# A state-space mixer's pair loop: intra-chunk products of both halves in one run, carries around the convolution

**Profile.** How to read it: one execution, slowest core, us unless ns; L and a number is a source line. 1 busy time by engine, 2 the same in 40 slices (tenths; PEclk the granted TensorE clock), 3 DMA queues, 4 the chain that set the end, 5 groups by cost and what they waited for, 6 DMA issues and landing times.

```text
span 1732.4 us, 31795 instructions
## 1 busy us (share of the span) xinstructions
PE 1677.2 (97%) x9960; PEld 1381.8 (80%) x9960; DVE 1401.4 (81%) x2307; ACT 1173.0 (68%) x2438; POOL 873.8 (50%) x650
## 2 busy tenths in 40 slices
PE   6889999999999999999999999999999999999978
PEld 6678878888788887888788887888878888788867
DVE  7779985799849997599966998489984999859984
ACT  3268872788638885488836887278863788458870
POOL 2236661467505664167623666057651666326663
PEclk9999999999999999999999999999999999999999
DMA  3333220322112221222113222033212222123213
GB/s 111 120 131 104 80 67 14 134 92 91 48 73 92 81 81 39 98 82 96 52 37 122 86 92 64 21 114 104 81 45 90 82 85 69 37 98 104 68 50 121
DMA packets 78665, 141.00 MB, mean 81 GB/s; under 512 B 18320, under 2 KB 20368, under 8 KB 77328
## 3 DMA queue, kind: packets, MB, share of 16 engines
q1 hardware_dynamic: 78480, 138.73, 24.9%
HBM read 132.41 MB, written 6.30 MB: 80 GB/s over the span
## 4 chain that ended last, share of the span: by engine, by line
PE 81%; issue 6%; POOL 4%; DVE 2%; ACT 1%; DMA 0%; POOLq 0%; SPq 0%; DVEq 0%; ACTq 0%
PE ps L785 40%; PE ps L815 19%; PE ps L867 6%; PE ps L878 6%; PE ps L854 6%; PE ps L841 3%; POOL wl L675 1%; POOL xdl L681 1%; DVE acc L1111 1%; PE ps L794 1%; PE ps L825 1%; POOL sqa L705 1%; POOL lm L689 1%; POOL th L761 0%; PE ps L831 0%
## 5 line engine op out<-in xcount | busy, mean ns | idle before, releaser
L785 PE MATMUL ps<-xnT_hi,wh 128*128 128x512 f32 x1144 | 473.8, 414 | 17.9 <-issue 11.7
L785 PE MATMUL ps<-xnT_hi,wl 128*128 128x512 f32 x1144 | 450.4, 394 | 0.0
L785 PE MATMUL ps<-xnT_lo,wh 128*128 128x512 f32 x1144 | 449.2, 393 | 0.0
L969 ACT ACTIVATE lm<-cb,sTg 128x128 f32<-128x128 f32 x1024 | 325.4, 391 | 115.0 <-PE ps L815 115.0
L696 POOL TENSOR_TENSOR gT<-y,zb 128x512 f32<-128x512 f32 x128 | 244.2, 1908 | 210.0 <-DVE y L1192 209.9
L1111 DVE SCALAR_TENSOR_TENSOR acc<-ps,cpar,acc 128x1023 f32<-128x1023 f32 (+2 forms) x216 | 276.8, 1282 | 48.4 <-ACT acc L949 42.4
L681 POOL TENSOR_TENSOR xdl<-xdt,sTg 128x512 f32<-128x512 f32 x128 | 137.4, 1074 | 282.3 <-DVE xdt L1150 252.6
L785 PEld LDWEIGHTS ps<-xnT_hi,wh 128*128 128x128 f32 x1144 | 216.4, 189 | 67.0 <-issue 29.2
L675 POOL TENSOR_TENSOR wl<-wraw,wh 128x512 fp32r<-128x512 f32 x141 | 183.3, 1300 | 156.4 <-ACT wh L942 156.4
L785 PEld LDWEIGHTS ps<-xnT_hi,wl 128*128 128x128 f32 x1144 | 215.8, 189 | 49.4
L785 PEld LDWEIGHTS ps<-xnT_lo,wh 128*128 128x128 f32 x1144 | 217.0, 190 | 38.8
(11 more groups left out here) (209 smaller groups left out, 3017.3 us busy)
## 6 DMA issues: line engine op xcount, KB each, us to landing
cb<-cum_rows SPq DMA_DIRECT2D x128, 512.0 KB, 3.9
wraw<-wt_in SPq DMA_DIRECT2D x144, 256.0 KB, 2.7
ow<-owt_in SPq DMA_DIRECT2D x8, 2048.0 KB, 7.7
xin<-x_in SPq DMA_DIRECT2D x8, 256.0 KB, 4.7
ffn_factor<-ff SPq DMA_DIRECT2D x8, 256.0 KB, 4.6
xc<-ffn_factor SPq DMA_DIRECT2D x8, 256.0 KB, 2.9
xc<-x_in SPq DMA_DIRECT2D x8, 256.0 KB, 3.0
out<-th SPq DMA_DIRECT2D x8, 256.0 KB, 2.0
```

The lines of the kernel that those rows point to most:

```text
L785: mm = pe.matmul(bank(proj_bank(n, h)), wt[:, n % 3, k * P:(k + 1) * P], xt[:, k, sl(h)], start=i == 0, stop=i == 3 * KT - 1)
L969: i = act.activation(lm[:, 2 * h + a, chunk(c)], cb[:, a, chunk(cc)], ACT.Relu, bias=sT[:, 0, cc, 2 * p + a:2 * p + a + 1], scale=-1.0)
```

**Timings so far.**

| what | value |
|---|---|
| time, median of three runs | 1737.35 us |
| time of the profiled execution | 1734.17 us |
| its span | 1732.4 us |
| TensorE matmuls busy | 1677.2 us (97%) |
| VectorE busy | 1401.4 us (81%) |
| ScalarE busy | 1173.0 us (68%) |
| GpSimd busy | 873.8 us (50%) |
| one pair, from 800.4 to 818.2 us: TensorE / VectorE / ScalarE / GpSimd busy | 17.80 / 16.78 / 15.51 / 12.30 us of 17.80 |
| mean time of a score product on VectorE, on GpSimd, in the pair loop of one group | 943 ns, 1283 ns |

**Task.**

```python
cum    = cumsum(dA within a chunk)
Ldec   = where(tril, exp(cum[i] - cum[j]), 0)
scores = einsum('bcihn,bcjhn->bcijh', C, B) * Ldec * dt[j]
y_intra = einsum('bcijh,bcjhp->bcihp', scores, x)
states  = einsum('bcjh,bcjhn,bcjhp->bchpn', dt * exp(cum[-1] - cum), B, x)
def step(s, inp):                       # over the chunks
    st, dc = inp
    return (dc * s + st, s)
_, prev = scan(step, 0, (states, exp(cum[-1])))
y_inter = einsum('bcihn,bchpn->bcihp', C * exp(cum), prev)
y = y_intra + y_inter + D * x           # then y * silu(gate), group norm, output projection
```

**Change tried.** On TensorE, `intra` of the first half of a pair moves behind the pair's last projection, so that it stands beside `intra` of the second half at the start of the next pair; only in the last pair of a group does it stay at the pair's end. `inter` of the first half follows these two runs, `inter` of the second half goes behind a projection, and `states` of both halves go behind projections too. `intra` of the second half writes to bank 2 and not to bank 6, and `turn_x` shares bank 3 with `states` and no longer has bank 2. On VectorE, the carries of the first half stand before the convolution and those of the second half after it; the sums of a pair (`combine`) go into the next pair's turn. The products of the second half's decays and scores are both made by GpSimd, where before one of the two was. ScalarE's and GpSimd's lists are rearranged with this. The diff, cut to its core:

```diff
@@ TensorE
             def turn_x(g, p, h):
                 need(pe, x_done, g, 3 + p)
-                if (p, h) == (0, 0):
-                    need(pe, s_out, g, 1)
+                if h:
+                    need(pe, xdt_done, g, 2 * p + 1)
+                elif p == 0:
+                    need(pe, s_out, g, 2)
                 else:
-                    need(pe, xdt_done, g, 2 * p + h)
+                    need(pe, state_step, g, 13 * p)
...
             def states(g, p, h):
                 need(pe, xdl_done, g, 2 * p + h + 1)
-                if (p, h) == (0, 0):
-                    need(pe, s_out, g, 2)
-                    need(pe, b_out, g, 2)
+                if h:
+                    need(pe, state_step, g, 13 * p + 7)
                 else:
-                    need(pe, state_step, g, 13 * p + 7 * h)
+                    need(pe, xdt_done, g, 2 * p + 2)
+                    if p == 0:
+                        need(pe, b_out, g, 2)
...
                 for p in range(NP):
                     more = p + 1 < NP
                     if p:
+                        intra(g, p - 1, 0)
                         intra(g, p - 1, 1)
-                        inter(g, p - 1, 1)
+                        inter(g, p - 1, 0)
                     turn_x(g, p, 0)
                     if more or not last:
                         project(g, 4 + 2 * p, 0)
+                    if p:
+                        inter(g, p - 1, 1)
                     turn_x(g, p, 1)
-                    states(g, p, 0)
                     if more or not last:
                         project(g, 4 + 2 * p, 1)
-                    states(g, p, 1)
-                    intra(g, p, 0)
+                    states(g, p, 0)
                     if more:
                         project(g, 5 + 2 * p, 0)
-                    inter(g, p, 0)
+                    states(g, p, 1)
                     if more:
                         project(g, 5 + 2 * p, 1)
+                    else:
+                        intra(g, p, 0)
+                        inter(g, p, 0)
@@ VectorE
                 for p in range(NP):
                     more = p + 1 < NP
+                    if p:
+                        combine(g, p - 1, 0)
                     xdt_(g, p, 0)
                     if p:
+                        silu_gate(g, p, 1)
+                    decayed_scores(g, p, 0)
+                    if p:
                         combine(g, p - 1, 1)
-                    decayed_scores(g, p, 0, 0)
                     xdt_(g, p, 1)
+                    decayed_scores(g, p, 1)
                     carry(g, p, 0)
-                    decayed_scores(g, p, 0, 1)
-                    decayed_scores(g, p, 1, 0)
-                    carry(g, p, 1)
                     if more:
                         convolve(g, 3 + p)
-                    combine(g, p, 0)
+                    carry(g, p, 1)
                     if more:
                         silu(g, 3 + p)
                         silu_gate(g, p + 1, 0)
-                        silu_gate(g, p + 1, 1)
+                    else:
+                        combine(g, p, 0)
@@ GpSimd
                     xdl_(g, p, 0)
                     if p:
-                        gate(g, p - 1, 1)
+                        gate(g, p - 1, 0)
...
                     xdl_(g, p, 1)
-                    decayed_scores(g, p)
+                    if p:
+                        gate(g, p - 1, 1)
+                    decayed_scores(g, p, 0)
                     if p:
                         add_sq(g, p - 1, 0)
+                    decayed_scores(g, p, 1)
+                    if p:
                         add_sq(g, p - 1, 1)
```

More of the change, by code:

```diff
@@ L520, in mixer @@
         lag, decay, e_done = sem("lag", 4 * NP), sem("decay", 4 * NP), sem("e_done", 4 * NP)
-        m_done, m_done_pool = sem("m_done", 3 * NP), sem("m_done_pool", NP)
+        m_done, m_done_pool = sem("m_done", 2 * NP), sem("m_done_pool", 2 * NP)
         y_intra, y_inter = sem("y_intra", 2 * NP), sem("y_inter", 2 * NP)
@@ L563, in mixer @@
         VAR_BANK = 7
+        INTRA_BANK = (6, 2)
         def proj_bank(n, h):
@@ L684, in xdl_, with decayed_scores @@
                                        .broadcast_to([P, CH, 2, HP]), ALU.mult), xdl_done)
-            def decayed_scores(g, p):
-                need(pool, decay, g, 4 * p + 4)
-                did(pool.tensor_tensor(lm[:, 3, :], lm[:, 3, :], sc[:, sl(1)], ALU.mult), m_done_pool)
+            def decayed_scores(g, p, a):
+                need(pool, decay, g, 4 * p + 3 + a)
+                did(pool.tensor_tensor(lm[:, 2 + a, :], lm[:, 2 + a, :], sc[:, sl(1)], ALU.mult), m_done_pool)
             def gate(g, p, h, back=0):
@@ L744, in group @@
                         low(g, 7 + 2 * p)
-                    gate(g, p, 0)
+                gate(g, NP - 1, 0)
                 for i in range(OW_POOL):
@@ L800, in output @@
                 if m < 4:
-                    event, k = ((xdt_done, 2 * NP), (state_step, 13 * NP), (y_sum, 2 * NP), (y_done, 2 * NP))[m]
+                    event, k = ((y_sum, 2 * NP), (state_step, 13 * NP), (y_sum, 2 * NP - 1), (y_done, 2 * NP))[m]
                     need(pe, event, g, k, back)
@@ L835, in turn_x @@
                 need(pe, x_done, g, 3 + p)
-                if (p, h) == (0, 0):
-                    need(pe, s_out, g, 1)
+                if h:
+                    need(pe, xdt_done, g, 2 * p + 1)
+                elif p == 0:
+                    need(pe, s_out, g, 2)
                 else:
-                    need(pe, xdt_done, g, 2 * p + h)
+                    need(pe, state_step, g, 13 * p)
                 for c in range(CH):
-                    mm = pe.transpose(bank(2)[:, chunk(c)], xc[:, p % 2, chunk(h * CH + c)], ident[:, :])
+                    mm = pe.transpose(bank(3)[:, chunk(c)], xc[:, p % 2, chunk(h * CH + c)], ident[:, :])
                 did(mm, x_turned)
@@ L857, in intra @@
             def intra(g, p, h, back=0):
[L858 to L861, removed]
+                need(pe, m_done_pool if h else m_done, g, 2 * p + 2, back)
+                if p:
+                    need(pe, y_sum, g, 2 * p + h - 1, back)
+                else:
                     need(pe, b_out, g, 2)
-                else:
-                    need(pe, y_sum, g, 2 * p + h, back)
                 for c in range(CH):
                     for a in range(2):
-                        mm = pe.matmul(bank(6)[a * HP:(a + 1) * HP, chunk(c)],
+                        mm = pe.matmul(bank(INTRA_BANK[h])[a * HP:(a + 1) * HP, chunk(c)],
                                        xdt[:, (h * CH + c) * CS + a * HP:(h * CH + c) * CS + (a + 1) * HP],
@@ L1067, in group @@
                         decays(g, p, 0, 1)
-                    decays(g, p, 1, 0)
-                    decays(g, p, 1, 1)
                     if not more and not last:
@@ L1073, in group @@
                         take(g, 3 + p, 4 + 2 * p, 0)
+                    decays(g, p, 1, 0)
                     if more or not last:
                         take(g, 3 + p, 4 + 2 * p, 1)
+                    decays(g, p, 1, 1)
                     if p:
                         square(g, p - 1, 0)
-                        square(g, p - 1, 1)
                     if 7 + 2 * p < tiles(last):
                         high(g, 7 + 2 * p)
+                    if more:
+                        tanh(g, 3 + p)
+                    if p:
+                        square(g, p - 1, 1)
+                    if more:
+                        tanh_gate(g, p + 1, 0)
                     scale_out(g, p)
                     if more:
-                        tanh(g, 3 + p)
-                        tanh_gate(g, p + 1, 0)
                         tanh_gate(g, p + 1, 1)
@@ L1150, in xdt_ @@
                 did(dve.tensor_tensor(xdt[:, sl(h)].rearrange("p (c a q) -> p c a q", c=CH, a=2),
-                                      bank(2).rearrange("p (c a q) -> p c a q", c=CH, a=2),
+                                      bank(3).rearrange("p (c a q) -> p c a q", c=CH, a=2),
                                       sT[:, 1, h * CH:(h + 1) * CH, 2 * p:2 * p + 2].unsqueeze(3)
@@ L1173, in carry, with decayed_scores @@
                         n += 1
-            def decayed_scores(g, p, h, a):
-                need(dve, decay, g, 4 * p + 2 * h + a + 1)
-                did(dve.tensor_tensor(lm[:, 2 * h + a, :], lm[:, 2 * h + a, :], sc[:, sl(h)], ALU.mult), m_done)
+            def decayed_scores(g, p, a):
+                need(dve, decay, g, 4 * p + a + 1)
+                did(dve.tensor_tensor(lm[:, a, :], lm[:, a, :], sc[:, sl(0)], ALU.mult), m_done)
             def combine(g, p, h, back=0):
@@ L1183, in combine @@
                 need(dve, gated, g, 2 * p + h - 1, back)
-                did(dve.scalar_tensor_tensor(y[:, h, :], xc[:, p % 2, sl(h)], dn[:, 0, p:p + 1], bank(6),
+                did(dve.scalar_tensor_tensor(y[:, h, :], xc[:, p % 2, sl(h)], dn[:, 0, p:p + 1], bank(INTRA_BANK[h]),
```

**Outcome.** About level: a run takes 0.23% more time than it did.

The kernel after takes 1741.68 us (median of 20 runs, 1739.88 to 1744.58), the kernel before 1737.28 us in as many runs; the ratio is 1.0023, 95% interval 1.0017 to 1.0028. It is slower by a little, not faster.

A forecast was written before the change was run, and what follows sets the result against it. The prediction took TensorE to bound the pair loop and summed 1737 us less a 28 us gain plus a 15 us loss to 1724 us. It predicted 1723 us, 1709 to 1737 us in 8 cases of 10.

The forecast's parts named there:

- TensorE bounds the pair loop: Pair loop: in one pair of 17.8 us TensorE's matmuls leave no idle time, while VectorE is busy for 16.8 us.
- a gain comes from fewer changes between kinds of products: Pair loop on TensorE: one entry and one exit go, 0.5 us a pair, 28 us over 56 pairs.
- The row of 0.67 us: Six state matmuls in pair 0, where nothing weighed on them: 0.67 us, against 0.93 us before the change.
- The second half's states wait for the first half's carries: Last pair of a group: both use one bank, so about 2.2 us lost in seven more groups, 15 us.
- every buffer is free about 1 us before TensorE asks for it: Claim that the rest hides: by the engines' order, buffers are free about 1 us before TensorE needs them.
- The strongest way to slower: Pair loop: margins break, TensorE waits 0.6 us more in each of 56 pairs, giving 1757 us; chance of slower 0.13.

**Why the prediction was wrong.**

The main cause of the outcome is a bank that the prediction did not look at. The change moves the second half's intra-chunk products to PSUM bank 2, so the first output product of every group, which uses bank 2, has to wait until VectorE has added up the last pair's second half. That sum stands late in VectorE's list, behind the low parts of the output weights. With the output's banks in another order, and nothing else changed, the kernel with the change took 1722.6 us in place of 1741.7 us; with that one wait added to the kernel before, it took 1755.7 us in place of 1737.7 us. This 19 us is the whole difference between forecast (1723 us) and result (1741.68 us).

Point by point:

- *TensorE bounds the pair loop and a gain comes from fewer changes between kinds of products: right in the main.* Forecast were 28 us from 56 pairs at 0.5 us. The seven distances from pair to pair got 31.3 us shorter over the eight groups, with a pair at 17.12 us in place of 17.76 us. Within a pair, the six state matmuls give about 0.28 us (0.86 to 0.58 us), the four half projections together 0.23 us and the two runs of `intra` 0.15 us (2 x 1.02 to 1.89 us). The 0.28 us is not the price of the change of kind alone. The row of 0.67 us that the prediction compared with stands ahead of `intra` too, and in the first pair of seven groups before, where GpSimd's multiplication had ended 1.0 to 1.7 us ahead of the states and not 0.13 us, the six took 0.76 us ahead of `intra`. That leaves at most 0.18 us for the change of kind; no run takes the two apart. The Trainium skill, "TensorEngine Tiling (Array Packing)", section "Key Properties", says that a change of the tiling mode drains TensorE. This case's trace agrees in direction, with 0.76 us ahead of products with 64 columns of weights against 0.58 us ahead of a projection, but it does not show that a drain is the cause.
- *The second half's states wait for the first half's carries at the end of seven more groups, 2.2 us each: the wait was right, its worth was not.* It measured 1.9 us. But with it removed alone the kernel took 1743.1 us, no faster than with it, since the output then waits longer for VectorE; it is worth 6 us only when the bank wait is gone too (1722.6 to 1716.6 us), where 15 us were forecast.
- *"By the order of the engines every buffer is free about 1 us before TensorE asks for it": this step failed.* It held for the pairs, where TensorE waits for nothing from the second to the seventh. It was not worked out for the end of the group. There the output's first product needs bank 2, and what frees the bank changed in one line of the diff from `(xdt_done, 2 * NP)`, the last reading of a transposition, to `(y_sum, 2 * NP)`, the sum of the last pair's second half. In the five loop groups the output waited 0.7 to 0.9 us for it, but in groups 0 and 6 about 4.1 us and in the last one 7.4 us, where 1.9 us, 1.9 us and 4.9 us had stood before.
- *The strongest way to slower, margins that break by 0.6 us in each pair, did not occur.* The second to the seventh pair ran without a wait; what was lost was lost once in a group.
- *Not foreseen: the clock.* Behind the 4.1 us waits the two output products ran at a granted clock of 0.87 and 0.81 in groups 0 and 6 and took 12.77 and 13.50 us, where both had taken 11.23 us. Behind the pause of 1.2 to 2.5 us at the loop's end, a half projection took about 4.5 us in all five loop groups, against two of five before. With the output's banks in another order, the output products of groups 0 and 6 are back at 11.17 and 11.18 us, so there this part went with the bank wait. A wait of another kind can cost the same: with the states' wait gone as well, the output products of group 0 took 12.76 us again, at 0.87, behind a wait of 2.4 us for the low part. The slow projections do not follow from the bank wait: with the banks in another order they remain in two of five groups, and in the other three the lower clock falls ahead of the pause. The cause of that share is open.
- *Luck.* That the kernel with the output's banks in another order took 1722.6 us, close to the forecast of 1723 us, is in part chance. The gain was 31 and not 28 us, the wait between the states was worth 6 and not 15 us, and some 10 us more were lost at the ends of the groups, which the prediction did not have (an estimate: 31.3 us less 6.0 us and less the 15.1 us that were kept).

**What to carry to other kernels.**

When a change gives a tile to another buffer, look for every user of that buffer, in the other stages too, and compare the new event that it waits for with the old one by its place in the list of the engine that gives it: here the change behind one entry in a table of waits cost 19 us, more than the 15 us that the reordering keeps without it. A saving on the engine that bounds a stage is only kept if the next stage can start earlier, so follow the shortened list to its first wait on another engine. Of two waits on the same chain the one removed first may give nothing; price them together as well as singly.

**What the runs showed of the hardware.**

- TensorE's granted clock fell behind some short pauses and not behind others. In the kernel before, the five pauses at the loop's end were 2.05 to 2.58 us long. Behind two of them, the shortest and the longest, the next half projection ran at a granted clock of 0.64 and 0.67 (4.5 and 4.3 us), behind the other three at 1.00 (2.9 to 3.0 us). In the kernel after it was 0.62 to 0.64 behind all five, of 1.2 to 2.5 us. What decides it was not found.
- VectorE and GpSimd slow each other where both read SBUF. The low part of the first gated tile took 2.31 us at 1476.16 in the kernel after, while GpSimd's two low parts of the output weights, 3.45 us together, ran from 1473.94 to 1477.39; in the kernel before the same instruction took 1.21 us at 1476.43, when GpSimd's two had ended at 1475.96. The Trainium skill, "SBUF — State Buffer", section "Who interferes with whom", says that a VectorE instruction with two SBUF inputs contends with a GpSimd instruction that reads SBUF; the trace agrees, 2.31 against 1.21 us. The loss can fall on GpSimd instead: at 1482.18 VectorE's low part kept its 1.22 us, and GpSimd's gating, which began 0.17 us later, took 2.20 us, against 1.26 us at 1464.30.
